# A graph layer and a max-plus network on one core: token blocks in another order, max-plus operands loaded earlier, and two products spread differently

## The chip, the cores and the metric

The kernel runs on one core of one Trainium2 chip. The metric is the device time of one execution in microseconds, as the median of several runs. TensorE (PE) multiplies matrices, VectorE (DVE), ScalarE (ACT) and GpSimd (POOL) work elementwise, and SyncE (SP) issues most transfers. The engines are ordered by semaphores that the code sets by hand.

## The reference

The input is x of 64 graphs by 256 nodes by 256 features, that is 16384 tokens of D = 256, and one 256 by 256 adjacency for each graph.

```
x = x + gnn(layernorm(x), adj):
    agg = eps * x + adj @ x;  h = silu(rmsnorm(agg @ W1 + b1));  out = h @ W2 + b2      (hidden width 1024)
x = x + ffn(layernorm(x)):
    t[tok, f]  = max over d of (x[tok, d] + Wt[f, d]) + bt[f]                            (max-plus product)
    cvx = max over p of (t * sl_cvx + of_cvx);  ccv = min over p of (t * sl_ccv + of_ccv)    (8 pieces each)
    trop = sigmoid(alpha) * cvx + (1 - sigmoid(alpha)) * ccv
    classical = gelu(x @ Wc + bc);  g = sigmoid(x @ Wg + bg)
    out = (g * trop + (1 - g) * classical) @ Wd + bd
```

## The kernel before, in words

There are four stages, and each ends before the next begins.

**Prepare** (0 to 53 us) makes tables from the weights.

**GNN** (53 to 1255 us) takes 32 steps over blocks of 512 tokens (two graphs, TT = 4 tiles of 128 tokens). In step i, PE runs in this order: `hidden(i)` (product with W1), `turn_adj(i+1)` (transposes), `turn_norm(i-3, 1)`, tile 0 of `project(i-1)` (product with W2, one tile is 8 products), `squares(i)` (sum for the RMS norm), tile 1 of `project(i-1)`, `aggregate(i+1)` (adjacency times features), tiles 2 and 3 of `project(i-1)`. Ahead of `aggregate` PE waits for `rest_done`, the end of DVE's `remainder(i-3)` (L738), since both use the same PSUM tile. ACT copies each half of the aggregate (L582), and `hidden(i+1)` waits for both copies. SP stores for each block the second layer norm: transposed (xT), the differences of neighbouring features in f32 (dx), and the differences as three bf16 parts (dxs).

**Tropical** (1255 to 12033 us) makes t for all tokens. PE adds one feature's difference to a running sum in PSUM, then ACT takes relu of it (the A chain, tokens from the start, 972 at a time, L1117), or DVE takes the maximum with one row of dx broadcast to all partitions (the V chain, tokens from the end, 990 at a time, L1141). PE takes 4 A passes and 3 V passes in turn, in one fixed order, so neither chain runs far ahead. POOL works on 1642 tokens in the middle by itself (L1016, L1021). The first operands `ax` and `vx` (parts of dxs, 16 units each) are loaded in groups at the start of this stage by `load_first` (L888), on ACT's and SP's queues. Behind them SP issues per unit 8 rows of dx (`t_row`, L922, a ring of 8), weights (`vwt`, `awt`), the next `vx` and `ax`, and stores of finished t. The stores of the first units write output buffers that POOL has cleared (`room_clear`).

**FFN** (12033 to 14231 us) takes 16 tiles of 1024 tokens, each in 8 units f of 128 hidden features. For each unit ACT makes 9 pieces of the piecewise functions, three relus of a chain in PSUM (the first is `begin`, L1481), one gelu and one tanh (`gate_of`). DVE combines them in 13 operations. POOL issues two adding transfers. PE makes three links of the chain (L1370, 4 records each), a product with Wc and one with Wg (L1351, 8 records each), and a slice of the product with Wd of the tile before (`down`, L1386). `down` has 64 products, 128 records in the profile (an f32 product shows as two), in slices of 11 in the units f = 1 to 5 and 9 in f = 6. Units 7 and 0 have none. DVE adds the finished quarters to x1 (`finish`, L1636) behind units 2, 3, 5 and 6, as `TAKE` has it. SP then stores tile i-2 (L1275) and loads x1 for tile i-1 (L1271, waits for that store to land), and POOL adds the bias to it by a transfer (L1326), which the next `finish` waits for. The buffer x1 is the same for all. For the last tile the chain is store, load, bias, then four `finish` (L1658) which also wait for `last_down` (L1429).

PE computes products ahead: in unit f it does Wc of unit f+1 and Wg of unit f+2 (`AHEAD = 3`). In the very first unit it does both products of two more units.

Of the kernel before, what the change touches and what calls it, by code (L numbers as in the profile page):

```python
# [18 lines left out]
P = 128  # L19
# [4 lines left out]
ds = bass.ds  # L24
# [42 lines left out]

class Shared:
# [35 lines left out]
    def hold_weights(self, ctx):  # L104

        self.wt = ctx.enter_context(self.nc.sbuf_tensor("wt", [P, self.FT, self.D + 1], F32))
        self.cut = ctx.enter_context(self.nc.sbuf_tensor("cut", [P, self.FT, self.D // 2], F32))

        self.ax, self.vx = (ctx.enter_context(self.nc.sbuf_tensor(n, [P, self.D // UNIT, BANK], BF16))
                            for n in ("ax", "vx"))  # L110
        self.awt = ctx.enter_context(self.nc.sbuf_tensor("awt", [P, 2, UNIT, 2, P], BF16))
        self.vwt = ctx.enter_context(self.nc.sbuf_tensor("vwt", [P, 2, UNIT // 2, 2, P], BF16))

# [140 lines left out]
def stage_gnn(s):  # L254
# [11 lines left out]
    with ExitStack() as ctx:  # L266
# [84 lines left out]
        with nc.Block() as block:  # L351
            @block.sync
            def _(sp):
                def store(i, par):
                    sp.wait_ge(x1_done, i + 1)
                    sp.dma_start(ov[:, ds(i * TT, TT), :], x1[:, par]).then_inc(x1_out[par], 16)

                def load_x(i, par):
                    sp.dma_start(xin[:, par], xv[:, ds(i * TT, TT), :]).then_inc(ld_x[par], 16)

                def load_adj(i, par):
                    sp.dma_start(adj[:, par], av[:, ds(i * TT, TT), :]).then_inc(ld_a[par], 16)

                def step(i, hh, par):
# [11 lines left out]
                    if late(i):  # L376
                        store_norm(i - 3)

                def store_norm(j):
                    sp.wait_ge(xT_done, j + 1)  # L380
                    sp.dma_start(s.xT_d.rearrange("(c p) t -> p c t", p=P)[:, :, j * W:(j + 1) * W], nxT[:]).then_inc(n_out, 16)
                    sp.wait_ge(dxT_done, j + 1)
                    sp.dma_start(s.dx_d.rearrange("(c p) t -> p c t", p=P)[:, :, j * W:(j + 1) * W],
                                 ndx[:].rearrange("p (c w) -> p c w", w=W)).then_inc(n_out, 16)
                    sp.wait_ge(lo_done, j + 1)
                    for m in range(PARTS):
                        sp.dma_start(s.dxs_d[m].rearrange("(c p) t -> p c t", p=P)[:, :, j * W:(j + 1) * W],
# [67 lines left out]
            def _(pe):  # L455
# [82 lines left out]
                def step(i, hh, par):  # L538
# [9 lines left out]
                    if not is0(i):  # L548
                        project(i - 1, 1 - par, (1,))
# [4 lines left out]
                    if not is0(i):  # L554
                        project(i - 1, 1 - par, range(2, TT))
# [95 lines left out]
            def _(dve):  # L651
# [134 lines left out]
                assert FT > FINISH and FT == TT + 4  # L786
# [23 lines left out]
def stage_tropical(s):  # L810
# [28 lines left out]
    X_IN = 2 * 16  # L839
    PASSES = 2 * D  # L840
    A_SPAN, V_SPAN = 2 * 2 * D, 3 * 2 * NQ
    with ExitStack() as ctx:
# [15 lines left out]

        ax_in = [sem("t_ax_in0"), sem("t_ax_in1"), sem("t_ax_in2")]
        vx_in = [sem("t_vx_in0"), sem("t_vx_in1"), sem("t_vx_in2")]  # L860
        awt_in, vwt_in = [sem("t_awt_in0"), sem("t_awt_in1")], [sem("t_vwt_in0"), sem("t_vwt_in1")]
# [9 lines left out]

        def part_of(u):
            return 0 if u < 8 else 1 if u < NU - 1 else 2

        GROUP = (8, 7, 1)

        def halves(width):
            return (0, 0, BANK), (HALF, BANK, width)

        def load_first(eng, x, units, begin, width, arrived):  # L880

            u0, u1 = units
            k = part_of(u0)
            eng.sem_inc(arrived[k], (GROUP[k] - PARTS) * X_IN)
            for p0, lo, hi in halves(width):
                for m in range(PARTS):
                    of = s.dxs_d[m, u0 * UNIT:u1 * UNIT, begin + lo:begin + hi]
                    eng.dma_start(x[p0 + m * UNIT:p0 + (m + 1) * UNIT, u0:u1, 0:hi - lo],  # L888
                                 of.rearrange("(u j) t -> j u t", j=UNIT)).then_inc(arrived[k], 16)

        with nc.Block() as block:
            @block.sync
            def _(sp):
# [11 lines left out]

                def load_awt(n):

                    at = (n // NU % (FT // 2)) * D + n % NU * UNIT
                    for p0 in (0, HALF):
                        sp.dma_start(awt[p0 + SEL:p0 + ROWS, n % 2], s.ws_d[:, at:at + UNIT]).then_inc(awt_in[n % 2], 16)  # L910

                def load_vwt(n):
                    at = (n // NU % (FT // 2)) * NQ + n % NU * UQ
                    for p0 in (0, HALF):
                        sp.dma_start(vwt[p0 + SEL:p0 + ROWS, n % 2], s.wp_d[:, at:at + UQ]).then_inc(vwt_in[n % 2], 16)
# [22 lines left out]
                def unit(c, i, k):  # L938
# [8 lines left out]
                    load_vwt(Q * NU + u + 1)  # L947
                    if kk == 0:
                        load_awt(n + 1)
                    elif kk == 2:  # L950
                        load_awt(n + 2)
# [37 lines left out]
            def _(pool):  # L989
# [8 lines left out]
                for x in (*aout, *vout):  # L998
                    pool.memset(x[:], 0.0).then_inc(room_clear, 1)
# [125 lines left out]
            def _(dve):  # L1125
                dve.sem_inc(v_maxed, 2 * XR)
# [25 lines left out]
def stage_ffn(s):  # L1152
# [38 lines left out]
    DOWN_SLOTS = FT - 2  # L1191
# [3 lines left out]
    with ExitStack() as ctx:  # L1195
# [43 lines left out]
        AHEAD = 3  # L1239
# [20 lines left out]
        with nc.Block() as block:  # L1260
# [81 lines left out]
            def _(pe):  # L1342
                NB = W // BANK

                def product(n, w, f, par, slot, banks=range(NB), fresh=False):

                    if not fresh and banks[0] == 0:
# [8 lines left out]
                def product_ahead(i, f, par, k, banks=range(NB)):  # L1356

                    ahead = f + 1 + k
# [32 lines left out]
                def step(i, h, par):  # L1391
                    for f in range(FT):
                        if f == FT - 2 and not is_last(i):
                            pe.wait_ge(ld_xT[1 - par], (h + par) * 16 + 16)
                        if is0(i) and f == 0:
# [8 lines left out]
                        else:  # L1404
                            link(i, f, 0)
                            product_ahead(i, f, par, 0, range(NB // 2))
                            link(i, f, 1)
                            product_ahead(i, f, par, 0, range(NB // 2, NB))
                            link(i, f, 2)
# [38 lines left out]
            def _(act):  # L1448
# [7 lines left out]
                def product_ahead(i, f, h, par, k):  # L1456

                    ahead = f + 1 + k
# [3 lines left out]
                    if k == 0:  # L1462
                        if ahead == FT and not is0(i):
                            act.wait_ge(o_ready, i * OQ)
                        gelu_of(ahead % FT, par if ahead < FT else 1 - par, 1)
                    else:

                        if f >= 2:
                            act.wait_ge(added[par][f % 2], h * ADDS + f // 2 * 16)
                        elif not is0(i):  # L1470
                            act.wait_ge(added[1 - par][f % 2], (h + par) * ADDS)
# [12 lines left out]
                def step(i, h, par):  # L1484
                    for f in range(FT):
# [31 lines left out]
                        if first:  # L1517
                            read_first(0)
                        link(1)
                        if first:  # L1520
                            read_first(1)
# [3 lines left out]
                        if first:  # L1525
                            read_first(2)
# [11 lines left out]

                def read_first(n):
                    act.wait_ge(h_ready, n + 1)  # L1540
# [153 lines left out]
```

## Time and profile before

| | us |
|---|---|
| median of 3 runs | 14235.34 (14231.41 to 14237.79) |
| the profiled execution | 14235.59 |
| its span | 14233.8 |
| DVE busy / ACT busy / PE busy | 13773.6 (97%) / 13372.4 (94%) / 10419.8 (73%) |
| POOL busy | 10835.8 (76%) |
| mean share of the 16 DMA engines, from 1315 to 12032 us | 0.82 |

The span is what the records cover. The profiled execution's own time is 1.8 us longer and lies 0.25 us above the median. Shares are means over stages with different limits: PE has 94% of the GNN and of the FFN and 67% of the tropical stage.

### The profile page before, as it was taken

To read this page: it belongs to the slowest core of one execution; us is meant where nothing else is said; L and a number is where in the kernel's file an instruction comes from. 1 tells how busy PE (TensorE), PEld (TensorE's weight loads), DVE (VectorE), ACT (ScalarE), POOL (GpSimd) and SP (SyncE) were. 2 spreads that over 40 slices of the span, in tenths; PEclk is the share of its full clock that TensorE was granted. 3 is DMA by queue.
4 is the path that set the end of the run, shared out by engine and by line. 5 is a ranking of instruction groups with operands and counts; after the bars stand their busy time and mean duration, and the time that the engine had idled before them with its cause. 6 is when DMAs were issued, how large, how long until landed. Compare 5 with 4: busy or idle time off the path is not lost. (4 is left out here: it accounts for less than half of the span.)

```text
span 14233.8 us, 230479 instructions
## 1 busy us (share of the span) xinstructions
PE 10419.8 (73%) x53084; PEld 3872.7 (27%) x53084; DVE 13773.6 (97%) x12827; ACT 13372.4 (94%) x15021; POOL 10835.8 (76%) x3921
## 2 busy tenths in 40 slices
PE   8996666666666666666666666666666666999999
PEld 5663111111111111111111111111111112444545
DVE  7887999999999999999999999999999998999999
ACT  5556999999999999999999999999999999999998
POOL 2336999999999999999999999999999910111111
PEclk9998999999999999999999999999999999999999
DMA  3225888888888888888888888888888876555555
GB/s 91 95 94 183 275 275 278 281 277 276 277 278 282 278 275 279 277 284 279 276 277 277 281 280 274 278 279 280 279 277 277 278 246 211 124 123 126 123 127 117
DMA packets 1098611, 3360.55 MB, mean 236 GB/s; under 512 B 123572, under 2 KB 349628, under 8 KB 1095490
## 3 DMA queue, kind: packets, MB, share of 16 engines
q1 hardware_dynamic: 971400, 2760.94, 59.4%
q0 software_dynamic: 124000, 587.15, 13.7%
q8 instruction: 458, 7.50, 0.2%
q10 hardware_dynamic: 2400, 2.07, 0.1%
q14 instruction: 353, 2.89, 0.1%
HBM read 3036.00 MB, written 163.79 MB: 225 GB/s over the span
## 5 line engine op out<-in xcount | busy, mean ns | idle before, releaser
L1117 ACT ACTIVATE t_achain<-t_achain 128x972 f32<-128x972 f32 x12240 | 10696.1, 1250 | 48.2 <-PE t_achain L1061 48.2
L1141 DVE SCALAR_TENSOR_TENSOR t_vchain<-t_row,cut,t_vchain 128x990 f32<-128x990 f32 x9144 | 10644.8, 1248 | 53.7 <-DMA t_row<-dx_scratch 49.7
L1061 PE MATMUL t_achain<-ax,awt 64*128 64x512 bf16 (+1 forms) x24576 | 4760.2, 376 | 3443.6 <-ACT t_achain L1117 3130.3
L1016 POOL TENSOR_TENSOR t_grun<-t_grun,t_grow 128x3284 f32<-128x3284 f32 x1020 | 6687.5, 6556 | 7.0
L1061 PE MATMUL t_vchain<-vx,vwt 64*128 64x512 bf16 (+1 forms) x18432 | 3617.8, 374 | 87.9 <-DVE t_vchain L1141 43.6
L1021 POOL TENSOR_SCALAR t_grun<-t_grun,wt 128x1642 f32<-128x1642 f32 x2040 | 3291.9, 1620 | 0.2
L1061 PEld LDWEIGHTS t_achain<-ax,awt 64*128 64x128 bf16 x24576 | 1177.6, 92 | 7737.5 <-ACT t_achain L1117 7678.8
L1322 POOL DMA_DIRECT2D f_cl<-f_gate x127 | 109.3, 861 | 1542.6 <-DVE f_gate L1570 1516.9
L1061 PEld LDWEIGHTS t_vchain<-vx,vwt 64*128 64x128 bf16 x18432 | 906.0, 93 | 1029.9 <-DVE t_vchain L1141 979.9
L1506 ACT ACTIVATE f_piece<-f_t,coef 128x1024 f32<-128x1024 f32 x768 | 920.9, 1232 | 6.6 <-DVE f_ccv L1602 6.6
L1370 PE MATMUL f_chain<-f_t,f_diag 128*128 128x512 f32 x1536 | 752.4, 613 | 154.5 <-ACT f_chain L1511 77.4
L430 POOL TENSOR_TENSOR g_sqa<-g_sq 128x512 f32<-128x512 f32 x32 | 40.6, 1268 | 656.6 <-ACT g_sq L618 656.6
L1351 PE MATMUL f_ps_h<-f_xT,f_wc 128*128 128x512 f32 x1024 | 485.1, 597 | 0.0
L1500 ACT ACTIVATE f_piece<-f_t,f_dif 128x1024 f32<-128x1024 f32 x384 | 460.7, 1233 | 19.6 <-DVE f_cvx L1622 18.7
L1351 PE MATMUL f_ps_h<-f_xT,f_wg 128*128 128x512 f32 x1024 | 460.4, 592 | 2.3 <-DMA f_wg<-in_L_ffn_Wg 2.3
L1315 POOL TENSOR_SCALAR f_diag<-ident,f_dif 128x128 f32<-128x128 f32 x16 | 10.1, 640 | 591.7 <-DVE f_rel L1557 591.7
L529 PE MATMUL g_ps_y<-g_w,g_h 128*128 128x256 f32 x2048 | 458.3, 380 | 0.0
L507 PE MATMUL g_ps_h<-g_agg,g_w 128*128 128x512 f32 x1024 | 451.6, 594 | 4.2 <-DVE g_h L753 2.7
L1370 PEld LDWEIGHTS f_chain<-f_t,f_diag 128*128 128x128 f32 x1536 | 290.2, 193 | 518.9 <-issue 261.8
L1386 PE MATMUL f_ps_o<-f_wd,f_cl 128*128 128x256 f32 x1920 | 429.1, 379 | 0.0
L529 PEld LDWEIGHTS g_ps_y<-g_w,g_h 128*128 128x128 f32 x2048 | 387.5, 190 | 64.8 <-issue 14.8
L618 ACT ACTIVATE g_sq<-g_h 128x512 f32<-128x512 f32 x256 | 161.1, 630 | 253.0 <-DVE g_h L753 248.2
(133 smaller groups left out, 6802.6 us busy)
## 6 DMA issues: line engine op xcount, KB each, us to landing
t_row<-dx_scratch SPq DMA_DIRECT2D x4608, 495.0 KB, 6.0
t_grow<-dx_scratch POOLq DMA_DIRECT2D x256, 1642.0 KB, 10.9
f_t<-t_scratch SPq DMA_DIRECT2D x128, 512.0 KB, 4.1
f_cvx<-f_ccv POOLq DMA_DIRECT2D x127, 512.0 KB, 6.4
f_cl<-f_gate POOLq DMA_DIRECT2D x127, 512.0 KB, 4.4
t_scratch<-t_vout SPq DMA_DIRECT2D x74, 495.0 KB, 4.9
vx<-dxs_scratch SPq DMA_DIRECT2D x576, 48.0 KB
vx<-dxs_scratch SPq DMA_DIRECT2D x576, 44.8 KB
```

The lines of the kernel that those rows point to most:

```text
L507: mm = pe.matmul(ps_h[:, f % 2], w1[:, c, f * P:(f + 1) * P], agg[:, c], start=(c == 0), stop=(c == DH - 1))
L529: mm = pe.matmul(ps_y[:, t], h[:, par, f, t * P:(t + 1) * P], w2[:, f], start=(f == 0), stop=(f == FT - 1))
L1016: pool.tensor_tensor(grun[:, f:f + 2], old, src, ALU.add).then_inc(g_moved, 1)
L1021: pool.tensor_scalar(grun[:, f], grun[:, f], BIG, s.wt[:, half * GF + f, d + 1:d + 2], ALU.min, ALU.max).then_inc(g_maxed, 1)
L1061: mm = pe.matmul(chain[:, lo:hi], weights[p0:p0 + HALF], x[p0:p0 + HALF, 0:hi - lo], start=first, stop=True, skip_group_check=True)
L1117: act.activation(achain[g][:, 0:AW], achain[g][:, 0:AW], ACT.Relu).then_inc(a_relued, 1)
L1141: ins = dve.scalar_tensor_tensor(chain, row[:, r], cut, chain, ALU.max, ALU.max)
L1351: mm = pe.matmul(ps_h[:, slot, b * BANK:(b + 1) * BANK], w[:, c, f * P:(f + 1) * P], xT[:, par, c, b * BANK:(b + 1) * BANK], start=(c == 0 ...
L1370: mm = pe.matmul(chain[:, b * BANK:(b + 1) * BANK], diag[:, f, m], t[:, f % TR, b * BANK:(b + 1) * BANK], start=False, stop=True, skip_gro ...
L1386: mm = pe.matmul(ps_o[:, q % 2, k % OT], cl[:, par, f, k * P:(k + 1) * P], wd[:, f], start=(f == 0), stop=(f == FT - 1))
L1500: act.activation(piece[:, k % AR], ti, ACT.Relu, bias=dif[:, 2 * side + 1, f, p:p + 1], scale=dif[:, 2 * side, f, p:p + 1]).then_inc(piece ...
L1506: act.activation(piece[:, k % AR], ti, ACT.Identity, bias=s.coef[:, 2 * side + 1, f, p:p + 1], scale=s.coef[:, 2 * side, f, p:p + 1]).then ...
```

## The change

1. In the GNN, step i works on block (i - 2) mod 32. So the last two blocks come first, and the tokens with which both chains begin are ready after four steps.
2. `load_first` and the first `vwt` and `awt` loads are taken out of the start of the tropical stage. SP issues them in GNN steps 12 to 15, after a wait for the stores of the first four blocks. The buffers are cleared by DVE and not by POOL, and SP waits for that only behind the first 8 row loads.
3. In the GNN PE takes tiles 1 and 2 of `project` ahead of `aggregate`, and only tile 3 behind it.
4. In the FFN `down` has 7 slices of 10 (the last has 4) in the units 1 to 7, and `finish` comes behind units 2, 4, 5 and 7. Wc is computed in the same unit that uses it and Wg one unit ahead (`AHEAD = 1`). This removes two products from the first unit.

```diff
 stage_gnn, sync engine
+                def block_of(i):
+                    return (i - 2) % NI
...
+                def max_plus_loads(n):
+                    sp.wait_ge(n_out, N_OUT * 4)
+                    begin = s.T - V_WIDE
+                    if n == 0:
+                        s.load_vwt(sp, 0)
+                        s.load_awt(sp, 0)
+                        s.load_first(sp, s.vx, (0, 8), begin, V_WIDE, s.vx_in)
+                    elif n == 1:
+                        s.load_first(sp, s.vx, (8, 15), begin, V_WIDE, s.vx_in)
+                    elif n == 2:
+                        s.load_first(sp, s.ax, (0, 8), 0, A_WIDE, s.ax_in)
+                    else:
+                        s.load_first(sp, s.ax, (8, 15), 0, A_WIDE, s.ax_in)
...
+                    if 12 <= i < 16:
+                        max_plus_loads(i - 12)
 stage_gnn, tensor engine
-                        project(i - 1, 1 - par, (1,))
+                        project(i - 1, 1 - par, range(1, TT - 1))
                     if not last:
                         if late(i):
                             pe.wait_ge(rest_done, i - 2)
                         aggregate(i + 1, 1 - par)
                     if not is0(i):
-                        project(i - 1, 1 - par, range(2, TT))
+                        project(i - 1, 1 - par, (TT - 1,))
 stage_tropical
+                    if i == 0 and k == 0:
+                        sp.wait_ge(room_clear, 4)
...
-                load_vwt(0)
-                load_awt(0)
-                load_first(sp, vx, (0, 8), v_begin(0), VW, vx_in)
-                sp.wait_ge(room_clear, 4)
...
-                for x in (*aout, *vout):
-                    pool.memset(x[:], 0.0).then_inc(room_clear, 1)
...
-                load_first(act, ax, (0, 8), 0, AW, ax_in)
-                load_first(act, vx, (8, NU - 1), v_begin(0), VW, vx_in)
-                load_first(act, ax, (8, NU - 1), 0, AW, ax_in)
...
+                for x in (*aout, *vout):
+                    dve.memset(x[:], 0.0).then_inc(room_clear, 1)
 stage_ffn
-    DOWN_SLOTS = FT - 2
+    DOWN_SLOTS = FT - 1
-        AHEAD = 3
+        AHEAD = 1
 product_ahead, on PE and on ACT
-                    ahead = f + 1 + k
+                    ahead = f + k
 PE, unit f
-                            link(i, f, 0)
                             pe.wait_ge(ld_wc, 16)
-                            product(1, wc, 0, 0, 1, fresh=True)
-                            link(i, f, 1)
-                            product(2, wg, 1, 0, 0)
-                            link(i, f, 2)
-                            product_ahead(i, f, par, 0)
```

## Rows read from the trace of the kernel before

**Rows 1.** Busy time by stretch: stretch, length, PE, PEld, DVE, ACT, POOL, clock, DMA share, GB/s.

```profile
55.00:1251.00 1196.00, 1129.42 (x4416) 776.16 (x4416) 999.08 (x1824) 611.20 (x928) 416.75 (x288) 0.98 0.29 94
1251.00:1315.00 64.00, 21.34 (x102) 5.27 (x103) 23.74 (x22) 25.17 (x29) 49.31 (x20) 0.58 0.98 277
1315.00:12032.00 10717.00, 7232.47 (x42908) 2012.64 (x42906) 10703.19 (x9196) 10708.55 (x12260) 10110.05 (x3313) 1.00 0.82 275
12080.00:14203.00 2123.00, 1975.86 (x5454) 1038.38 (x5455) 1989.73 (x1706) 1965.91 (x1774) 241.29 (x268) 0.98 0.56 123
```

**Rows 2.** Waits of PE from 0 to 1251 us: total, times, longest.

```profile
PE g_ps_a L481 <- DVE n_xn L738: 22.7, 28, 0.9
```

**Rows 3.** Timeline of one GNN step: start, length, work, idle before it.

```profile
620.49 3.69 PE L481 MATMUL g_ps_a<-g_adjT,g_xn 128*128 128x256 f32 x16 [0.86 <-DVE n_xn L738]
...
624.01 7.07 PE L529 MATMUL g_ps_y<-g_w,g_h 128*128 128x256 f32 x32
...
624.22 0.60 ACT L582 ACTIVATE g_agg<-g_ps_a 128x512 f32<-128x512 f32 x1 [1.05 <-PE g_ps_a L481]
...
630.58 1.22 DVE L744 TENSOR_TENSOR n_part<-n_xn,n_part 128x1024 bf16<-128x1024 f32 x1
...
632.93 0.75 DVE L753 TENSOR_SCALAR g_h<-g_ps_h,b 128x512 f32<-128x512 f32 x1 [1.14 <-PE g_ps_h L507]
```

**Rows 4.** Timeline of the start of the tropical stage, SP's queue and DVE.

```profile
1255.26 0.59 SPq L915 DMA_DIRECT2D vwt<-wp_scratch  x2
...
1260.71 7.39 SPq L922 DMA_DIRECT2D t_row<-dx_scratch  x8
...
1278.26 7.08 DVE L1141 SCALAR_TENSOR_TENSOR t_vchain<-t_row,cut,t_vchain 128x990 f32<-128x990 f32 x6 [27.13 <-DMA t_row<-dx_scratch]
...
1296.20 5.66 SPq L922 DMA_DIRECT2D t_row<-dx_scratch  x8
...
1310.22 7.03 DVE L1141 SCALAR_TENSOR_TENSOR t_vchain<-t_row,cut,t_vchain 128x990 f32<-128x990 f32 x6 [12.45 <-DMA t_row<-dx_scratch]
```

**Rows 5.** DMA queues (q1 SP, q10 ACT) from 1250 to 1300 us: packets, MB, share.

```profile
q1 hardware_dynamic: 3352, 7.21, 54.6%
q10 hardware_dynamic: 2400, 2.07, 21.2%
```

**Rows 6.** Timeline of the FFN, PE alone, one tile.

```profile
12304.40 4.05 PE L1386 MATMUL f_ps_o<-f_wd,f_cl 128*128 128x256 f32 x18
...
12342.83 3.10 PE L1370 MATMUL f_chain<-f_t,f_diag 128*128 128x512 f32 x4 [2.40 <-ACT f_chain L1511]
...
12353.22 4.91 PE L1386 MATMUL f_ps_o<-f_wd,f_cl 128*128 128x256 f32 x22
12357.97 1.88 PE L1370 MATMUL f_chain<-f_t,f_diag 128*128 128x512 f32 x4
```

**Rows 7.** Timeline of the FFN, ACT alone: `begin` of the next unit.

```profile
12386.62 1.19 ACT L1481 ACTIVATE f_chain<-f_t,f_dif 128x1024 f32<-128x1024 f32 x1
...
12403.38 1.20 ACT L1481 ACTIVATE f_chain<-f_t,f_dif 128x1024 f32<-128x1024 f32 x1
```

**Rows 8.** Timeline of the first unit of the FFN.

```profile
12074.37 3.60 PE L1351 MATMUL f_ps_h<-f_xT,f_wg 128*128 128x512 f32 x8
12074.57 1.11 ACT L1454 ACTIVATE f_cl<-f_ps_h,bc 128x1024 f32<-128x1024 f32 x1 [2.91 <-PE f_ps_h L1351]
```

**Rows 9.** Timeline of the end: DVE's last unit is over, the last sum.

```profile
14211.59 1.22 DVE L1644 TENSOR_TENSOR f_cvx<-f_cvx,f_ccv 128x1024 f32<-128x1024 f32 x1
...
14230.58 0.69 DVE L1658 TENSOR_TENSOR f_x<-f_ps_h,f_x 128x512 f32<-128x512 f32 x1 [0.17 <-PE f_ps_h L1429]
```

**Rows 10.** DMA issues from 14190 to 14234 us: KB each, us to landing.

```profile
out_x<-f_x SPq DMA_DIRECT2D x1, 1024.0 KB, 6.7
f_x<-x_scratch SPq DMA_DIRECT2D x1, 1024.0 KB, 5.3
f_x<-bd POOLq DMA_DIRECT2D x1, 1024.0 KB, 9.8
```

More of the change, by code:

```diff
@@ L65, in early, with part_of, halves @@
     return isinstance(i, int) and i < 2
+GROUP = (8, 7, 1)
+X_IN = 2 * 16
+def part_of(u):
+    return 0 if u < 8 else 1 if u < 15 else 2
+def halves(width):
+    return (0, 0, BANK), (HALF, BANK, width)
 class Shared:
@@ L112, in hold_weights, with load_first, load_awt, load_vwt @@
         self.vwt = ctx.enter_context(self.nc.sbuf_tensor("vwt", [P, 2, UNIT // 2, 2, P], BF16))
+        self.ax_in, self.vx_in = ([ctx.enter_context(self.nc.semaphore(f"t_{n}_in{k}")) for k in range(3)]
+                                  for n in ("ax", "vx"))
+        self.awt_in, self.vwt_in = ([ctx.enter_context(self.nc.semaphore(f"t_{n}_in{k}")) for k in range(2)]
+                                    for n in ("awt", "vwt"))
+    def load_first(self, eng, x, units, begin, width, arrived):
+        u0, u1 = units
+        k = part_of(u0)
+        eng.sem_inc(arrived[k], (GROUP[k] - PARTS) * X_IN)
+        for p0, lo, hi in halves(width):
+            for m in range(PARTS):
+                of = self.dxs_d[m, u0 * UNIT:u1 * UNIT, begin + lo:begin + hi]
+                eng.dma_start(x[p0 + m * UNIT:p0 + (m + 1) * UNIT, u0:u1, 0:hi - lo],
+                              of.rearrange("(u j) t -> j u t", j=UNIT)).then_inc(arrived[k], 16)
+    def load_awt(self, eng, n):
+        nu = self.D // UNIT
+        at = (n // nu % (self.FT // 2)) * self.D + n % nu * UNIT
+        for p0 in (0, HALF):
+            eng.dma_start(self.awt[p0 + SEL:p0 + ROWS, n % 2], self.ws_d[:, at:at + UNIT]).then_inc(self.awt_in[n % 2], 16)
+    def load_vwt(self, eng, n):
+        nu, uq = self.D // UNIT, UNIT // 2
+        at = (n // nu % (self.FT // 2)) * (self.D // 2) + n % nu * uq
+        for p0 in (0, HALF):
+            eng.dma_start(self.vwt[p0 + SEL:p0 + ROWS, n % 2], self.wp_d[:, at:at + uq]).then_inc(self.vwt_in[n % 2], 16)
 def newton_rsqrt(dve, sh, n, var, root, done, at):
@@ L838, in stage_tropical @@
     XR = UQ
-    X_IN = 2 * 16
     PASSES = 2 * D
@@ L870, in v_begin @@
             return b * -VW + (T - VW)
[L872 to L889, printed above, removed]
         with nc.Block() as block:
@@ L1345, in product @@
                 def product(n, w, f, par, slot, banks=range(NB), fresh=False):
-                    if not fresh and banks[0] == 0:
+                    if not fresh and banks[0] == 0 and not (isinstance(n, int) and n < 2):
                         pe.wait_ge(h_read, n - 1)
@@ L1392, in step @@
                     for f in range(FT):
-                        if f == FT - 2 and not is_last(i):
+                        if f == FT - 1 and not is_last(i):
                             pe.wait_ge(ld_xT[1 - par], (h + par) * 16 + 16)
+                        link(i, f, 0)
                         if is0(i) and f == 0:
-                            link(i, f, 0)
                             pe.wait_ge(ld_wc, 16)
-                            product(1, wc, 0, 0, 1, fresh=True)
-                            link(i, f, 1)
-                            product(2, wg, 1, 0, 0)
-                            link(i, f, 2)
-                            product_ahead(i, f, par, 0)
[L1404 to L1409, printed above, removed]
+                        product_ahead(i, f, par, 0, range(NB // 2))
+                        link(i, f, 1)
+                        product_ahead(i, f, par, 0, range(NB // 2, NB))
+                        link(i, f, 2)
                         product_ahead(i, f, par, 1)
```

63 lines of the change are left out of this document (24 added, 39 removed).

## The prediction

> **What bounds the kernel now.** I read the busy time by stretch first, since the three large stages have different limits. In the GNN, PE is busy 94% of the time (1129 of 1196 us), DVE 84%. In the tropical stage, from 1315 us on, DVE and ACT are both busy 99.9% and PE 67%, so nothing in its body can gain but by fewer passes, and the change takes none away. Its start differs: for 64 us all four engines are mostly idle while DMA is at 0.98. In the FFN, PE, DVE and ACT have 93%, 94% and 93%, so no engine alone bounds it on average and single units must be looked at [rows 1].
>
> Then I read PE's waits in the GNN. One stands out: `aggregate` waits for DVE's `remainder`, 22.7 us in 28 steps, 0.81 each [rows 2]. The timeline of a step shows where it lies: PE idles 0.86 us, does `aggregate`, then two tiles in 7.07 us, while ACT copies the aggregate within a microsecond of its end [rows 3].
>
> At the start of the tropical stage, the timeline shows SP begin at 1255.3, its first row load at 1260.7, and DVE begin at 1278.3. DVE uses 8 rows and waits another 12.45 us, because the next 8 loads were issued only at 1296.2, behind SP's other transfers [rows 4].
>
> In the FFN I read PE's timeline for one tile and ACT's `begin`. With a slice of 22 records a unit takes 16.76 us (12386.62 to 12403.38) [rows 7], and PE goes from link to slice to link without idling [rows 6]. So such a unit is PE's. A unit without a slice is not: there PE waits for ACT's relu (2.40 us in one) [rows 6].
>
> **The change part by part.**
>
> *GNN order.* Tile 2 now runs ahead of `aggregate`. A tile takes 7.07 / 2 = 3.5 us [rows 3], more than the 0.9 us for which PE waited, so `rest_done` is there in time. What is late next? `aggregate` ends one tile ahead of `hidden` and not two, and ACT's second copy (0.60 us) started about when the aggregate ended [rows 3], so 3.5 us cover it. `hidden` comes 0.86 us sooner. DVE must be free for it: it ended L744 at 631.80, waited 1.14 us for PE and began L753 at 632.93 [rows 3]. 1.14 is more than 0.86, so PE stays the bound, with 0.3 us left. Term: -22. Bounds: at most 22.7 [rows 2]; if DVE's spare time is really half as long, 0.57 x 28 = 16, and with jitter 10.
>
> *Loads within the GNN.* SP issues 28 transfers more in steps 12 to 15. Issues of SP take 7.39 / 8 = 0.9 us even when the queues are full [rows 4], so under 7 us in a step of some 36 (1196 us for 32 steps and a tail) [rows 1], on a queue that loads two steps ahead, with DMA at 0.29 [rows 1]. Nothing is queued behind them that is needed in the same step. The wait for four blocks' stores is 8 steps old. Cost: 0. The block order changes no work.
>
> *Start of the tropical stage.* What is taken out is ACT's whole queue, 2.07 MB with 21.2% of 50 us, that is 10.6 us of all 16 engines, and on SP's queue 0.82 MB (six `vx` pieces and the weights). SP's queue needed 54.6% of 50 = 27.3 us for 7.21 MB, 3.8 us for a MB, so 3.1 us. Together 13.7 us [rows 5]. As DMA was at 0.98 here [rows 1], all that follows comes that much sooner. SP also begins with rows 5.45 us sooner (1260.71 to 1255.26) [rows 4], which partly overlaps. The clearing of four buffers goes to DVE, which would wait 27 us there, so it is covered, and what is late next is still the rows. PE's first passes no longer wait for loads, but V passes are interleaved, so ACT can't run ahead of DVE by more than a few passes. I take 15, the 13.7 and a little of the 5.45, as DMA was full. Term: -15. Bounds: -5.4, if only SP's earlier start counts, and -27, if DVE begins 15 us sooner and the second wait of 12.45 us goes too.
>
> The Trainium skill ("DMA: Bandwidth & Descriptors", Queues, rings and completion order) says that each DMA engine goes round robin between the queue rows that have work. By this rule SP's rows, which had a third of the engines beside ACT's and POOL's queues, get half of them, which speaks for the larger gain; the sum with it would be 12 us lower. The shares above (54.6 against 21.2%) show no even thirds, so I keep the sum by bytes.
>
> *Start of the FFN.* The first unit loses two products, Wc of unit 1 and Wg of unit 2. A product is 8 records. A record of 256 columns takes 4.75 / 22 = 0.216 us (12353.22 to 12357.97) [rows 6], one of 512 twice that, 0.43, so 3.45 us for a product. Both lie on the path: ACT waited 2.91 us for the first and began again at PE's next product [rows 8]. Term: -6.9. Bound: -4, if ACT's table load and queue then set the pace.
>
> *Slices of `down`.* Two records fewer in units 1 to 5: 5 x 0.43 = 2.15 us less. Unit 6 goes from 18 to 20 records: 0.43 more. Unit 7 gets 8 records, 1.7 us, ahead of a link for which PE otherwise waits on ACT; PE had time there. The new unit is 16.76 - 0.43 = 16.33 us. DVE's mean is 1989.73 us for some 127 units = 15.7, ACT's 15.5 [rows 1], and a unit with `finish` has about 0.35 more than the mean, 16.0. So PE still bounds units 1 to 6, with 0.3 us left. Net -1.72 a tile, for tiles 1 to 15: -26. Bounds: -15, if DVE or the links between ACT and PE take part of it; and -35, if PE's shorter pauses keep its clock. After the pause of 2.40 us four links took 3.10 us [rows 6], against 1.88 in the full-clock row below [rows 6]; where that goes a tile gains over 1 us more. This is TensorE at 1.2 instead of 2.4 GHz for part of that row. The Trainium skill ("TensorE: Matmul & The Clock Gate", Part 1) has the clock follow how busy PE has been, and by it 8 more records in unit 7 would help; the sum would be some 8 us lower. One such row doesn't say in how many tiles the pause is long enough, so I leave it in the range.
>
> *The end.* This part costs. The fourth `finish` of tile 14 now comes behind DVE's last unit (14211.6) and not one unit sooner [rows 9]. Behind it come store 6.7, load of x1 5.3, and bias 9.8 us [rows 10], one after another: 14211.6 + 0.7 + 6.7 + 5.3 + 9.8 = 14234.1, then four sums of 0.69 us [rows 9] until 14236.9 and small gaps of 0.3. The last sum ended at 14231.3 [rows 9]. Term: +6. Bounds: +4 and +10. PE's `last_down` starts about a microsecond later at most (it has 16 records more in the unit, mostly in pauses), and is hidden by this chain.
>
> **Sum** against the profiled execution's 14235.6 (its span and 1.8 us around it): -22 - 15 - 6.9 - 26 + 6 = -63.9, so 14171.7. The median is 0.25 us less: 14171.4. I say 14172.
>
> **Rivals.**
>
> A. *DVE becomes the GNN's bound.* For it: only 0.3 us are left, and its 21 us from the last L753 on are one serial chain. Against: 1.14 us of waiting. The GNN gains 10: 14183. Chance 0.12.
>
> B. *The start stays with the rows.* If rows, POOL's loads and stores alone fill DMA, only 5.4 us are gained: 14181. Chance 0.12.
>
> C. *The second wait for rows goes too* (the round robin above is such a mechanism). 12 us more: 14160. Chance 0.12.
>
> D. *FFN units don't shrink to 16.33* but are held at about 16.5 by DVE's `finish` and the links. For it: DVE and ACT at 94% and 93%. Half of the 26 is lost: 14185. Chance 0.10.
>
> E. *Slower: the x1 chain delays `finish` in each tile.* The store of tile i-2 now waits for the unit-7 `finish`, and the load waits for the store. With the fourth `finish` a unit later, store, load and bias have two units less one store to go by. They need 6.7 + 5.3 + 9.8 = 21.8 us [rows 10] from the end of unit 7, and the first `finish` is behind unit 2, three units of 15.4 to 16.8 or some 48 us later. Even with transfers slowed by half there are 15 us left. To turn the sign, 64 us in 15 tiles, it must be late by 4.3 us a tile, so the chain must take 52 us. Chance 0.03, at 14240 or more.
>
> My forecast has the rest, 0.51.
>
> **How the numbers follow.** The bounds of the terms are about 12, 12, 3, 11 and 4 us; they are independent, so together some 20. From 14172 the range 14150 to 14194 holds the forecast and most of A, B, C and D. A measurement of this kernel tells about 0.2% or 28 us from no change, so faster is below 14207. That fails only if two large terms fail together, (16 us and more from A or B, and 15 from D), 0.05, or by E. Chances: faster 0.92, same 0.05, slower 0.03.
>
> **What would show it.** In the GNN no wait of L481 for `n_xn`, and a step 0.8 us shorter; a wait of `hidden` for ACT's copy, or L753 with no wait for PE, would show A. DVE's first L1141 about 15 us after the stage begins, and the second wait of about 12 us still there; gone under C. FFN units 1 to 6 of 16.33 us between two `begin`, and 6.9 us less before unit 1. At the end DVE waits for the bias transfer and no more for `last_down`. The prediction is wrong if another wait takes the place of PE's in units 1 to 6, or if the GNN's DVE has no spare time.

## The result and the profile after

The changed kernel took 14124.97 us (median of 4 runs, 14124.54 to 14136.75) beside 14236.57 for the kernel before: ratio 0.9923, 95% interval [0.9909, 0.9937]. It is about 111 us faster. The forecast was 64 us, and the range ended at 14150, so the prediction was wrong in size, though not in sign.

I split both profiled executions at the same events. The GNN ends where SyncE issues the first of the last block's three `dxs_scratch` stores, the max-plus stage with VectorE's last operation on `t_vout`. The FFN's body is cut at ScalarE's `begin`, one per unit, and "the interval of unit u" runs from its `begin` to the next.

| stretch, us | before | after | difference | predicted |
|---|---|---|---|---|
| start to that `dxs` issue | 1251.16 | 1222.39 | -28.8 | -22 |
| max-plus stage | 10781.5 | 10762.6 | -18.9 | -15 |
| to `begin` of unit 1 | 46.31 | 38.26 | -8.1 | -6.9 |
| intervals of units 2 to 7, 15 tiles | 1480.5 | 1454.0 | -26.5 | -26 |
| intervals of unit 1, 15 tiles | 257.65 | 251.60 | -6.1 | 0 |
| intervals of unit 0, 15 tiles | 265.10 | 239.55 | -25.6 | 0 |
| `begin` of the last unit to the end | 43.8 | 46.7 | +2.9 | +6 |
| span | 14233.8 | 14122.9 | -110.9 | -63.9 |

(The first tile's seven intervals, 107.76 us, did not change. Unit 7 is counted in 14 tiles, since the last is in the end's row.) The slices gave just what was worked out. Two rows of the table were not in the sum at all, and one of them is 26 us.

The busy time by stretch after, columns as in [rows 1]:

```profile
55.00:1222.00 1167.00, 1123.59 (x4416) 779.93 (x4416) 999.21 (x1824) 608.28 (x928) 416.80 (x288) 0.98 0.31 99
1222.00:1286.00 64.00, 38.99 (x194) 9.55 (x194) 50.24 (x45) 48.17 (x55) 48.83 (x18) 0.73 0.90 311
1286.00:11985.00 10699.00, 7228.02 (x42816) 2009.08 (x42816) 10678.85 (x9177) 10686.91 (x12234) 10113.56 (x3311) 1.00 0.82 276
12024.00:14094.00 2070.00, 1977.57 (x5483) 1043.59 (x5484) 1993.41 (x1709) 1971.56 (x1779) 241.39 (x268) 0.99 0.56 125
```

The work is the same and the idle time is less: in the 64 us behind the GNN, VectorE is busy for 50 us instead of 24 (3.5 of the 50 are the clearing).

**GNN.** The timeline of one step after:

```profile
603.46 7.07 PE L596 MATMUL g_ps_y<-g_w,g_h 128*128 128x256 f32 x32
...
610.37 3.62 PE L548 MATMUL g_ps_a<-g_adjT,g_xn 128*128 128x256 f32 x16
...
614.02 0.60 ACT L649 ACTIVATE g_agg<-g_ps_a 128x512 f32<-128x512 f32 x1 [1.05 <-PE g_ps_a L548]
...
618.03 1.22 DVE L811 TENSOR_TENSOR n_part<-n_xn,n_part 128x1024 bf16<-128x1024 f32 x1
...
619.28 0.75 DVE L820 TENSOR_SCALAR g_h<-g_ps_h,b 128x512 f32<-128x512 f32 x1
```

`aggregate` (L548) has no pause ahead of it, where [rows 3] had 0.86 us. VectorE goes from L811 to L820 with no wait for TensorE, where it had waited 1.14. A step fell from 35.79 to 34.72 us, 1.07 and not 0.86.

**Start of the max-plus stage.** SyncE's queue and VectorE after:

```profile
1226.96 4.62 SPq L955 DMA_DIRECT2D t_row<-dx_scratch  x8
...
1242.73 10.55 SPq L955 DMA_DIRECT2D t_row<-dx_scratch  x8
```

```profile
1231.26 2.41 DVE L1169 SCALAR_TENSOR_TENSOR t_vchain<-t_row,cut,t_vchain 128x990 f32<-128x990 f32 x2 [0.53 <-DMA t_row<-dx_scratch]
1236.46 16.33 DVE L1169 SCALAR_TENSOR_TENSOR t_vchain<-t_row,cut,t_vchain 128x990 f32<-128x990 f32 x14 [2.79 <-DMA t_row<-dx_scratch]
1257.62 7.04 DVE L1169 SCALAR_TENSOR_TENSOR t_vchain<-t_row,cut,t_vchain 128x990 f32<-128x990 f32 x6 [4.83 <-DMA t_row<-dx_scratch]
```

The queues in the 50 us from 1222 on (packets, MB, share of 16 engines):

```profile
q1 hardware_dynamic: 4257, 12.09, 72.2%
q0 software_dynamic: 544, 3.36, 17.0%
```

VectorE's first maximum comes 8.9 us behind the last `dxs` issue instead of 27.1, and the single wait of 12.45 us [rows 4] has become three of 2.79, 4.83 and 0.73 us. SyncE's queue now carries 12.09 MB where it carried 7.21 [rows 5].

**FFN.** TensorE and ScalarE's `begin` in one unit with a slice, after:

```profile
12343.36 4.48 PE L1414 MATMUL f_ps_o<-f_wd,f_cl 128*128 128x256 f32 x20
12347.68 1.88 PE L1398 MATMUL f_chain<-f_t,f_diag 128*128 128x512 f32 x4
```

```profile
12343.23 1.20 ACT L1501 ACTIVATE f_chain<-f_t,f_dif 128x1024 f32<-128x1024 f32 x1
...
12359.56 1.20 ACT L1501 ACTIVATE f_chain<-f_t,f_dif 128x1024 f32<-128x1024 f32 x1
```

A slice has 20 records, and the unit takes 12359.56 - 12343.23 = 16.33 us, as worked out. TensorE does not idle in it.

**The end.** VectorE, TensorE and the transfers after:

```profile
14117.60 2.48 DVE L1668 TENSOR_TENSOR f_x<-f_ps_h,f_x 128x512 f32<-128x512 f32 x4 [14.17 <-DMA f_x<-bd]
```

```profile
14090.92 27.79 PE L1449 MATMUL f_ps_h<-f_wd,f_cl 128*128 128x256 f32 x128
```

```profile
out_x<-f_x SPq DMA_DIRECT2D x1, 1024.0 KB, 5.1
f_x<-x_scratch SPq DMA_DIRECT2D x1, 1024.0 KB, 5.2
f_x<-bd POOLq DMA_DIRECT2D x1, 1024.0 KB, 8.3
```

The last sums now wait for the bias transfer, 14.17 us, and no more for `last_down`. The three transfers landed in 18.6 us together and not in the 21.8 of [rows 10], which is the 3 us by which this term was too large.

**The missing 26 us.** The intervals of unit 0 differ mainly in five tiles. VectorE's loop holds two tiles, and its jump back falls into the intervals of unit 0 in tiles 4, 6, 8, 10 and 12. Those took 21.7 to 21.9 us before and take 16.9 to 17.6 after: 22.5 us of the 25.6. Of the other 3.1, 2.0 are in the last tile (17.3 and 15.3). VectorE in tile 4, before:

```profile
12590.94 1.23 DVE L1626 TENSOR_TENSOR f_ccv<-f_ccv,f_piece 128x1024 f32<-128x1024 f32 x1
12594.98 1.28 DVE L1600 SCALAR_TENSOR_TENSOR f_cvx<-f_t,coef,f_piece 128x1024 f32<-128x1024 f32 x1 [2.81 <-ACT f_piece L1500]
12600.90 1.28 DVE L1602 SCALAR_TENSOR_TENSOR f_ccv<-f_t,coef,f_piece 128x1024 f32<-128x1024 f32 x1 [4.64 <-ACT f_piece L1506]
```

and after:

```profile
12528.47 0.68 DVE L1646 TENSOR_TENSOR f_x<-f_ps_o,f_x 128x512 f32<-128x512 f32 x1
12531.39 1.28 DVE L1610 SCALAR_TENSOR_TENSOR f_cvx<-f_t,coef,f_piece 128x1024 f32<-128x1024 f32 x1 [2.24 <-issue]
12532.60 1.28 DVE L1612 SCALAR_TENSOR_TENSOR f_ccv<-f_t,coef,f_piece 128x1024 f32<-128x1024 f32 x1
```

Before, VectorE paused 2.81 us ahead of the loop's first instruction and again 4.64 us between the first and the second. After, only the first pause is left. In these rows both pauses are put down to ScalarE; in three of the five tiles the second is put down to "issue", that is to nothing that the profile shows. TensorE waited 7.6 us behind it.

### The profile page after: what moved, and what is told of

Read it like the earlier page. It is cut to its first block and busy times, and to the rows that moved or that the text cites. A ratio compares the mean times of both kernels' runs of the same rounds, so it can differ in the third digit from the quotient of the medians.

```text
span 14122.9 us, 230479 instructions
## 1 busy us (share of the span) xinstructions
PE 10419.3 (74%) x53084; PEld 3876.7 (27%) x53084; DVE 13774.3 (98%) x12831; ACT 13370.6 (95%) x15021; POOL 10839.1 (77%) x3917
## 5 line engine op out<-in xcount | busy, mean ns | idle before, releaser
L1090 PE MATMUL t_achain<-ax,awt 64*128 64x460 bf16 (+1 forms) x24576 | 4771.4, 377 | 3391.8 <-ACT t_achain L1143 3100.6
L1090 PE MATMUL t_vchain<-vx,vwt 64*128 64x478 bf16 (+1 forms) x18432 | 3627.4, 375 | 107.6 <-DVE t_vchain L1169 61.4
L596 PEld LDWEIGHTS g_ps_y<-g_w,g_h 128*128 128x128 f32 x2048 | 388.2, 191 | 65.0 <-issue 14.8
L1414 PEld LDWEIGHTS f_ps_o<-f_wd,f_cl 128*128 128x128 f32 x1920 | 364.8, 190 | 94.4 <-issue 50.2
```

Of the source, the lines that this page charges most:

```text
L596: mm = pe.matmul(ps_y[:, t], h[:, par, f, t * P:(t + 1) * P], w2[:, f], start=(f == 0), stop=(f == FT - 1))
L1090: mm = pe.matmul(chain[:, lo:hi], weights[p0:p0 + HALF], x[p0:p0 + HALF, 0:hi - lo], start=first, stop=True, skip_group_check=True)
L1414: mm = pe.matmul(ps_o[:, q % 2, k % OT], cl[:, par, f, k * P:(k + 1) * P], wd[:, f], start=(f == 0), stop=(f == FT - 1))
```

## The experiments

Each gives the median, the ratio to the kernel before on the same chip, and where the verdict rests on it the profiled execution cut as in the table above.

**1. The GNN's order alone.**

```diff
-                        project(i - 1, 1 - par, (1,))
+                        project(i - 1, 1 - par, range(1, TT - 1))
...
-                        project(i - 1, 1 - par, range(2, TT))
+                        project(i - 1, 1 - par, (TT - 1,))
```

> The kernel before with tiles 1 and 2 of project ahead of aggregate, nothing else. Theory P (the pause of PE costs the whole distance between tile 1's last product and the aggregate's first, 1.07 us a step, and not the recorded 0.86): the step goes from 35.78 to 34.71 us, the stage ends 28.8 us sooner, the time is 14207 or 0.2% less. Rival O (the block order has a part in it): the step becomes 34.92 and the gain is 23 us.

Measured: 14207.22 beside 14236.16, ratio 0.9979 [0.9969, 0.9989]. The last `dxs` store was issued at 1221.51, 29.6 us sooner, so the whole gain of this stretch belongs to the order. The waits of VectorE in the GNN (total, times, longest) show the rest of it, before:

```profile
DVE g_h L753 <- PE g_ps_h L507: 122.6, 166, 8.2
```

and in this run:

```profile
DVE g_h L753 <- PE g_ps_h L507: 91.3, 138, 9.0
```

VectorE waits for TensorE 28 times less, once a step, and 31.3 us less. TensorE's own recorded wait was 22.7 us [rows 2]. The 22.7 is an undercount. Where TensorE waits for nothing, a record reaches past the start of the next one: in the changed kernel's step above, 603.46 + 7.07 = 610.53, and `aggregate` starts at 610.37. Recorded idle time is counted from such an end, so the recorded 0.86 us is a pause of 1.02, nearly the 1.07 by which the step fell.

**2. Block order, loads within the GNN and clearing on VectorE, without the GNN's order and the FFN's edits.**

```diff
+                    if 12 <= i < 16:
+                        max_plus_loads(i - 12)
...
-                load_first(act, ax, (0, 8), 0, AW, ax_in)
...
+                for x in (*aout, *vout):
+                    dve.memset(x[:], 0.0).then_inc(room_clear, 1)
```

> The kernel before with the block order, the loads within the GNN and the clearing on DVE, nothing else. Theory: GNN unchanged at 1251.2 for the last store issue, the tropical stage 19 us shorter, of that the first DVE maximum 8.9 us behind the last store issue and not 27.1. Rival (part of the 19 us comes from where the other edits shift the stage): under 14 us. Time 14217 against 14222 or more.

Measured: 14198.84, ratio 0.9975 [0.9964, 0.9985], runs from 14192 to 14218. The GNN kept its length (1249.57), and the first maximum came 9.3 us behind the last `dxs` issue. Two things did not fit. The max-plus stage was only 2.3 us shorter in the profiled execution, which was the longest of the runs, so this trace by itself does not show the expected 19 us. And the FFN, whose text had not changed, was 15 us shorter: four of its five long intervals of unit 0 were now 17.1 us and the fifth 17.2. For the first, VectorE's waits from 1500 us on, in this run:

```profile
DVE t_vchain L1169 <- DMA t_row<-dx_scratch: 28.4, 10, 11.7
```

and in the changed kernel:

```profile
DVE t_vchain L1169 <- DMA t_row<-dx_scratch: 11.8, 9, 3.2
```

That is 16.6 us more than in the changed kernel, just what the stage lacks of its 18.9. The longest of these waits, in this run:

```profile
6347.91 2.15 POOL L1074 DMA_DIRECT2D t_scratch<-t_grun  x4
```

```profile
6374.71 7.08 DVE L1169 SCALAR_TENSOR_TENSOR t_vchain<-t_row,cut,t_vchain 128x990 f32<-128x990 f32 x6 [11.72 <-DMA t_row<-dx_scratch]
```

Half way through the stage GpSimd stores four results of 821 KB each. In each of the 14 profiles VectorE waits for a row behind these stores, and goes on 14 to 37 us after their issue. Only the length of the wait differs: 3.2 us in the kernel before and in the changed one, 11.7 here, 10.1 in run 12, 2.1 to 6.6 in the others. That the stores make the row late was not tried by itself.

The second finding, the shorter FFN, asked for a theory C: where VectorE's loop code lies decides how long the pause at the jump is, and this edit shifts that code.

**3. The FFN's edits alone.**

```diff
-    DOWN_SLOTS = FT - 2
+    DOWN_SLOTS = FT - 1
...
-        AHEAD = 3
+        AHEAD = 1
```

> The kernel before with the FFN edits alone (seven slices, one product less ahead, four sums behind units 2, 4, 5, 7). Theory F (all that the FFN gains comes from these edits): 63 us less, 14173, unit 7 to 0 of the tiles 4, 6, 8, 10, 12 at about 17.3 and not 21.7 us. Rival C (the place of the code in memory, which the other edits shift too, sets DVE's stall at the loop's start): the stall stays at 7.3 us and the gain is about 40 us, 14196.

Measured: 14189.86, ratio 0.9968 [0.9957, 0.998]. Body 2070.75 instead of 2111.02. The five intervals of unit 0 stayed at 21.9 to 22.0 us. So the FFN's own edits are worth 40 us there: 27.9 in the intervals of units 2 to 7, 10.1 in those of unit 1 and 2.2 in those of unit 0. The 22 us of the long pause are not theirs.

**4 and 5. Two parts of what stands around unit 1.** One takes the fourth `finish` one unit later, the other the load of x1.

```diff
+    TAKE = {2: 0, 3: 1, 5: 2, 7: 3}
```

> The kernel before with only the fourth sum of x1 moved from behind unit 6 to behind unit 7, so the store of a tile and the load of x1 behind it move too; slices as before. Theory X (DVE's stall of 7.3 us at the loop's start, and the late adding transfer in the other tiles, come from what the load of x1 does at that moment): tiles 4, 6, 8, 10, 12 take about 133.5 and not 138 us, the others up to 1 us less, the end 4 us more: 20 to 30 us less, 14210. Rival S (the seven slices give it, by shorter pauses of PE): the units stay at 21.7, the end costs 4 to 6 us more, 14240. Rival C (place of code): anything, but a change of the stall alone.

```diff
-                        if f == 3 and not is0(i):
+                        if f == 4 and not is0(i):
```

> The kernel before with only the load of x1 moved by one unit on SP's queue, from the end of unit 7 to the end of unit 0. DVE's program is the same. Theory X (the load of x1 is what DVE's fetch of code and the adding transfer collide with at the loop's start): the unit of 21.7 us in tiles 4, 6, 8, 10, 12 falls to 17 to 18, the wait for the adding transfer (10.8 us in 12) goes away, 20 to 30 us less, about 14210. Rival C (the place of DVE's code): 21.7 stays, only the adding transfer's wait goes, at most 10 us less.

Measured: 14227.42, ratio 0.9993 [0.9983, 1.0003], and 14221.08, ratio 0.9985 [0.9975, 0.9994]. The long intervals of unit 0 stayed at 21.3 to 22.0 in both, so theory X (the load of x1 makes the pause) falls. What changed is unit 1: -8.1 us over 15 tiles in the one, -13.4 in the other. The first ends a wait of VectorE; the waits from 12090 to 14090 us, before:

```profile
DVE f_cvx L1566 <- DMA f_cvx<-f_ccv: 10.8, 12, 1.6
```

and with the fourth `finish` late:

```profile
DVE f_cvx L1567 <- DMA f_cvx<-f_ccv: 1.3, 1, 1.3
```

The second does not end the wait (11.1 us, 17 times) but moves it. TensorE in unit 1 of tile 3, before:

```profile
12476.45 3.59 PE L1370 MATMUL f_chain<-f_t,f_diag 128*128 128x512 f32 x4 [3.16 <-ACT f_chain L1511]
```

and with the load of x1 late:

```profile
12473.25 1.98 PE L1370 MATMUL f_chain<-f_t,f_diag 128*128 128x512 f32 x4 [1.91 <-ACT f_chain L1511]
```

Before, the adding transfer came 1.17 us late, VectorE, ScalarE and TensorE passed that on, and TensorE's pause of 3.16 us was followed by four links in 3.59 us instead of 1.98. The granted clock of these links (the value before the DMA share), before:

```profile
12476.40:12480.10 3.70, 3.65 (x5) 1.59 (x6) 3.67 (x4) 2.31 (x3) 0.25 (x1) 0.54 0.95 216
```

and with the load of x1 late:

```profile
12473.20:12475.10 1.90, 1.85 (x5) 0.89 (x6) 1.90 (x3) 1.90 (x3) 0.25 (x1) 1.00 0.87 162
```

It was 0.54, nearly all of it at 1.2 GHz, against 1.00, 2.4 GHz. The interval before was 18.28 us. With the load late the wait sits in unit 2, where a slice keeps TensorE busy, and the interval is 15.52.

**6. The place of the code alone.** 16 increments of a semaphore that nobody reads, on VectorE, ahead of its FFN loop; nothing else.

```diff
+                for _ in range(16):
+                    dve.sem_inc(pad, 1)
                 dve.sem_inc(alu_done, ENDS)
```

> The kernel before with 16 semaphore increments that nobody waits for on DVE ahead of the FFN's loop, so that the loop's code lies elsewhere. Theory X: the unit stays at 21.7 us and the time within 0.1% of before. Rival C: the stall at the loop's start changes by some us in each of six passes, 5 to 30 us in all.

Measured: 14220.77 beside 14243.28, ratio 0.9984 [0.9974, 0.9993]. VectorE in tile 4:

```profile
12593.49 1.28 DVE L1600 SCALAR_TENSOR_TENSOR f_cvx<-f_t,coef,f_piece 128x1024 f32<-128x1024 f32 x1 [2.81 <-ACT f_piece L1500]
12594.69 1.28 DVE L1602 SCALAR_TENSOR_TENSOR f_ccv<-f_t,coef,f_piece 128x1024 f32<-128x1024 f32 x1
```

The pause of 2.81 us is there and that of 4.64 is gone, as theory C has it. The interval of unit 0 is 17.1 or 17.2 us in the five tiles, 23 us less in all; in the profiled execution some of it comes back, 1.5 us in unit 0 of the other tiles, 5.0 in unit 1 and 1.7 in unit 2, and the FFN's body is 2096.2 us, 14.8 less. The medians differ by 22.5 us, the profiled executions, on two chips, by 13.2. Sixteen instructions that do nothing make the kernel faster, with an interval that excludes no change.

**7 to 9. Theory C in both directions, and the sum of the parts.** Run 7 is the changed kernel with the clearing back on GpSimd, so that VectorE's code ahead of the FFN is shorter by the four clearing instructions:

```diff
-                for x in (*aout, *vout):
-                    dve.memset(x[:], 0.0).then_inc(room_clear, 1)
...
+                for x in (*aout, *vout):
+                    pool.memset(x[:], 0.0).then_inc(room_clear, 1)
```

> The changed kernel with one thing undone: GpSimd clears the four output buffers again, as before, so that VectorE's instructions behind them stand where they stood. Theory C (where VectorE's loop code lies decides between a pause of 7.3 and one of 2.2 us at the start of each double tile of the FFN): the intervals from unit 7 to unit 0 ahead of tiles 4, 6, 8, 10 and 12 go back from 17.2 us to about 21.8, the FFN's body from 2052.9 to about 2075, the kernel from 14125 to about 14147; the max-plus stage changes by under 5. Rival D (the FFN's own new order took the pause away, by what runs beside it): they stay at 17.2, the time at 14125. Rival P (the clearing itself on VectorE matters in the max-plus stage): the first maximum comes some 4 us sooner and the stage is shorter, 14120.

Run 8 is run 3 with the 16 increments of run 6:

> The FFN's edits alone, and 16 increments of an unused semaphore on VectorE ahead of its FFN loop. Theory C: the intervals from unit 7 to unit 0 ahead of tiles 4, 6, 8, 10 and 12 fall from 21.9 to about 17.2, the body from 2070.8 to about 2050, which is the changed kernel's 2052.9, and the kernel from 14190 to about 14169. Rival D: nothing changes, 14190.

Run 9 is the changed kernel with the edits of run 3 undone:

> The changed kernel with the FFN's edits undone: the GNN's order, the loads within it and the clearing on VectorE. If the parts add up as in the profiles so far: the last store of the parts is issued at 1222 as in the changed kernel, the max-plus stage takes 10762 to 10768 (that of the loads alone took 10779 in its profile, with one row 11.7 us late), and the FFN's body 2096 with the short pause, as in the run with the loads alone: 14125 + 8 + 43 - 3, some 14173. If the max-plus stage's gain belongs only to one execution: 14180 to 14190.

| run | median | ratio to before | FFN body | interval of unit 0, tiles 4, 6, 8, 10, 12 |
|---|---|---|---|---|
| changed kernel | 14124.97 | 0.9923 [0.9909, 0.9937] | 2052.9 | 17.6, 17.3, 16.9, 17.3, 17.2 |
| 7 | 14140.87 | 0.9935 [0.9918, 0.9951] | 2072.4 | 22.0, 21.9, 22.0, 22.0, 21.9 |
| 3 | 14189.86 | 0.9968 [0.9957, 0.998] | 2070.8 | 22.0, 21.9, 22.0, 21.9, 21.9 |
| 8 | 14170.61 | 0.9956 [0.9939, 0.9972] | 2049.3 | 17.0, 17.3, 17.3, 16.9, 17.3 |
| 9 | 14169.54 | 0.9956 [0.994, 0.9973] | 2098.1 | 17.2, 17.1, 17.2, 17.1, 17.1 |

(The expectations call this the interval "from unit 7 to unit 0": `begin` of unit 0 is issued within unit 7's step.)

The expectations' rival D (the FFN's own order took the pause away; it is not rival D of the prediction) falls in all three. Rival P falls too: in run 7 the max-plus stage takes 10762.1 us, 0.5 less than in the changed kernel. The intervals of the ratios of 7 and the changed kernel overlap, so the verdict rests on the profiles, where five intervals differ by 4.6 us each. VectorE in tile 4 of run 7:

```profile
12525.91 1.28 DVE L1610 SCALAR_TENSOR_TENSOR f_cvx<-f_t,coef,f_piece 128x1024 f32<-128x1024 f32 x1 [2.23 <-issue]
12532.11 1.28 DVE L1612 SCALAR_TENSOR_TENSOR f_ccv<-f_t,coef,f_piece 128x1024 f32<-128x1024 f32 x1 [4.92 <-issue]
```

What VectorE waits for is read from the DMA queues. In run 7 the line for 12530 to 12531 us is

```profile
q14 instruction: 1, 0.01, 1.9%
```

One packet of the kind "instruction" lands just ahead of 12532.11, as two do from 12523 to 12524, ahead of 12525.91. Before, they lie at 12593 and 12599, ahead of 12594.98 and 12600.90. In the changed kernel two lie at 12529, ahead of 12531.39, and the next, at 12535, makes nobody wait. The page of the changed kernel counts them over the whole span:

```profile
q14 instruction: 350, 2.87, 0.1%
```

That is 8.2 KB each. The times are alike at all 70 jumps of the 14 profiles. VectorE begins the loop 1.9 to 2.0 us behind the start of one packet, and the next packet starts 5.5 to 6.5 us behind that one. Where the long pause is, in the kernel before and in runs 1, 3, 4, 5 and 7, VectorE's second instruction begins 1.7 to 1.8 us behind the start of that next packet. Where it is not, the second instruction has begun 2.6 to 3.3 us before that packet starts. So these times fit code that arrives by DMA in pieces: the jump back makes VectorE wait for one piece, and with the long pause the loop's second instruction lies in the next. That these packets are VectorE's is inferred from the times, since the profile does not name the engine. The Trainium skill ("Runtime: NRT & Kernel Launch", Instruction fetch mechanics) says that code is fetched ahead in sequence and that a taken branch out of the fetched window forces a DMA fetch before execution goes on. The trace agrees, by the times above. It states blocks of 16 KiB. The packets of one other queue of this kind have 16.4 KB, those of this queue 8.2 KB and come 5.5 to 6.5 us apart; here the measurement decides.

Run 9 also settles the max-plus stage: 10760.0 us, 21.5 less than before, with the last `dxs` issue at 1220.9. Its 64.7 us and the 46.3 of run 3 add up to 111.0 us, the changed kernel's gain.

**10 to 12. More shifts, on the changed kernel:** 16, 64 and 112 increments at the place of run 6.

> The changed kernel with 16 increments of an unused semaphore on VectorE ahead of its FFN loop. Theory C says that the place decides, not the increments themselves: either nothing changes (17.2 us, 14125, since 16 increments gave the short pause in the kernel before too), or the pause moves to other tiles with a change of up to 5 us in each. A theory in which more instructions ahead of the loop always shorten the pause would give under 17.2 in all of them and 14110 or less.

> The changed kernel with 64 increments of an unused semaphore on VectorE ahead of its FFN loop. The trace shows VectorE's instructions arrive in pieces of 8 KB by a queue of their own, one such piece just ahead of each pause. Theory C, by place: nothing is known of where a piece begins, so either the body stays at 2052.6 us, or a pause of up to 5 us is back in five of the intervals (body about 2074), or the remaining 2.2 us go too (body about 2042, kernel 14110). The rival, that a longer prologue always helps, allows only the first and the third.

> The same with 112 increments, for another place in the 8 KB. Theory C: one of the same three results, and over the shifts 0, about 4, 20, 64 and 112 at least one of them with the long pause; if none but the unshifted one has it, the place matters only in a narrow stretch.

Measured: 14120.05, 14120.05 and 14125.95 us, ratio 0.9921 [0.9904, 0.9937] each time, bodies 2052.6, 2049.3 and 2055.8, and the five intervals at 16.9 to 17.6 throughout. No shift brought the long pause back and none removed the short one. The long pause was there with no shift and gone with 4, 16, 20, 68 and 116 instructions more, counting the four of the clearing. So the shifts leave open whether some other one would bring it back; that the place decides, and not the mere number of instructions, rests on the packet times above. None of the three is measurably better than the changed kernel, so no version to recommend came out of it. The profiled execution of the last run, 14137.9 us, waited 10.1 us for a row behind GpSimd's stores in the max-plus stage, as run 2 did; such a wait would also account for the one run of the changed kernel at 14136.75, but that one was not profiled.

## Why the prediction was wrong

**The step that failed is the sum itself: it had no term for VectorE's jump back.** Part "Slices of `down`" named all work of the FFN as that of the edits, and costed the other edits at nothing for the FFN: the four clearing instructions were weighed only where they run, at the start of the max-plus stage. The runs showed 22.5 us in five intervals that come from the instructions ahead of VectorE's loop. Run 6 has the gain with the FFN's text untouched, run 7 loses it with the FFN's new text in place. What it is worth to the FFN's body is 14.8 us (run 6), 19.5 (run 7) or 21.4 (run 8 beside run 3). The pause stood in the trace of before, 7.45 us in the tile shown and 7.2 to 7.3 in four more, and I had read the FFN's units only in tiles where it does not occur.

**GNN, -22 with "at most 22.7".** The mechanism was right and the bound was wrong: 28.8 us in the profile, 29.6 in run 1. The recorded idle time of TensorE was taken for the whole pause. VectorE's waits fell by 31.3 us in the same stretch. The Trainium skill ("Perfetto Trace Analysis", Summary: the profiler window per engine type) says that the end of a TensorE record is an estimate, which fits a pause that is 1.07 us a step and is shown as 0.86. The sign named for rival A did appear: L820 follows L811 with no wait for TensorE, so VectorE's spare 0.3 us are used up. But the loss did not come, the step fell by the whole 1.07.

**Start of the max-plus stage, -15.** 18.9 us in the profile, 21.5 in run 9. The first maximum came 18.2 us sooner and the wait of 12.45 us shrank by 4 us, so it lies between the forecast and rival C; a few microseconds went back to waits for rows later in the stage (11.8 instead of 9.4 us from 1500 us on) and for TensorE (5.2 instead of 0.8). The sum by bytes was too low because the queues moved more, 310 instead of 253 GB/s over 50 us, with the 2400 packets of ScalarE's queue [rows 5] gone; that these had slowed the others was not tried by itself.

**Start of the FFN, -6.9:** 8.1. In the four variants of the changed kernel (runs 7 and 10 to 12) the stretch took 36.3 to 39.3 us, so this term is good to a microsecond or two.

**Slices, -26:** 26.5. Rival D did not come; units took 16.33 us to the second digit.

**Unit 1, no term of its own:** 6.1 us here, 10.1 in run 3. The forecast had this as a bound ("if PE's shorter pauses keep its clock"). Runs 4 and 5 show its source in a late adding transfer beside the load of x1: 1.17 us late, plus 1.6 us of links at the lower clock behind the pause. In the changed kernel VectorE waits for that transfer once, 1.6 us.

**The end, +6:** 2.9, by transfers that landed in 18.6 and not 21.8 us. Rival E did not come: no tile shows a wait of `finish`.

The range failed because it was made of the bounds of the terms that I had. With the GNN's pause at its true size, the foreseen terms give 28.8 + 18.9 + 8.1 + 26.5 - 2.9 = 79.4 us, 14156, within the range. The gain at the jumps and the 6 us of unit 1 took it out. The foreseen terms had missed by 15.5 us together, all to the same side: 7 in the GNN, 4 at the start of the max-plus stage, 3 at the end and 1.7 in the FFN.

## What to carry to other kernels

Read the first instructions behind every hardware loop's jump back, in each engine: a pause there with no releaser, or with one that had long been done, may be code that arrives by DMA, and here four instructions more or less ahead of the loop made or ended one of 4.4 to 5.0 us a turn. When a part of the program got faster whose text did not change, shift its code by itself before you credit the edit. And measure a pause of TensorE by what waits for it or by the length of a step, since its recorded idle time was too short here, 0.86 for 1.07 us.

## What the runs showed of the hardware

Sixteen instructions that do nothing, ahead of VectorE's loop, took 22 us (by the medians) off a kernel of 14243, by ending a pause of 4.4 to 4.6 us at each of five jumps; in the changed kernel the four clearing instructions decided it. The other pause at the jump, 2.2 to 2.8 us, was there at every shift tried. In the max-plus stage VectorE waits for a row behind the four stores that GpSimd issues half way, in each of the 14 profiles, for 2.1 to 11.7 us; from 1500 us on no wait at another place is over 4.8. VectorE is busy 99.8% of that stage, so little can hide such a wait: with 10.1 us (run 12) the stage is 10.8 us longer than in the changed kernel with 3.2.
